# Attention with routed experts on one core: the last three key heads in another order, and the expert tiles listed in two parts

## The edit

The last three key heads are walked for batches 0, 1 and 2 first, then for batch 3 alone, so batches 0 to 2 are complete after step 28 of 0 to 31 and batch 3 after step 31. A third set of attention weights is kept for that. Routing has two parts: blocks that three batches fill in any case (`EARLY` = 9 of the 47 tiles) are listed in a first table, with a row buffer and gathers of their own; the other 38 in a second. The second part (batch 3's logits, choice, places, lists and table) is issued between the tile steps 1 to 6. The one-hot comparisons become wide ones of 128x512 on VectorE, apart from three pairs of tokens' tiles on GpSimd; ScalarE multiplies in the token number. Three of the tile loop's PSUM buffers go from two banks to one. The expert weights are loaded in reverse order, one of them after the last projection; the row of `ff_ln_w` comes by DMA instead of a product.

```diff
+EARLY = ((B - 1) * S * TOPK - E * (P - 1) + P - 1) // P
+ORDER = [(g, b) for g in range(KV - 3) for b in range(B)] + [(g, b) for g in range(KV - 3, KV) for b in range(B - 1)] \
+    + [(g, B - 1) for g in range(KV - 3, KV)]
+TAB = (slice(0, EARLY), slice(EARLY, TILES))
+POOL_BLOCKS, DVE_BLOCKS = (4, 5, 7), (0, 1, 2, 3, 6)
...
             run_steps(pe, step)
-            ranks(0)
-            probT(*last, 1)
-            value(*last, 0)
-            rows_T(1)
...
-            lists(2)
-            counts()
-            lists(3)
-            tables()
+            output(*before(*last))
+            ranks(1)
+            ranks(2)
+            value(*last, 0)
+            probT(*last, 1)
+            counts(0)
+            lists(0)
+            lists(1)
+            value(*last, 1)
+            block_order(0)
+            for n in range(2, NT - 2):
+                lists(n)
+            output(*last)
+            tables(0)
...
                 if not known or 0 <= i < TILES:
                     par = c % 2
+                    if known and i == EARLY:
+                        pe.wait_ge(tab_set, 4)
...
+                    if known and i == 1:
+                        rows_T(3)
...
+                    if known and i == 2:
+                        logits(3)
+                    if known and i == 3:
+                        counts(1)
+                        ranks(3)
...
+                if known and i == 4:
+                    block_order(1)
+                if known and i == 5:
+                    lists(NT - 2)
+                    lists(NT - 1)
+                if known and i == 6:
+                    tables(1)
...
+            def equals(n):
+                if n in (0, NT - 2):
+                    dve.wait_ge(place_set, 1 + n // (NT - 2))
+                if n >= NT - 2:
+                    dve.wait_ge(list_ps, n - NT + 3)
+                dve.tensor_tensor(one_hot[:, n % (NT - 2), 1, :, :], number[:, None, :].to_broadcast([P, TOPK, P]),
+                                  place_f[:, 1, n, :, None].to_broadcast([P, TOPK, P]), ALU.is_equal)\
+                   .then_inc(equal_set, 1)
+                if n not in POOL_BLOCKS:
+                    dve.tensor_tensor(one_hot[:, n % (NT - 2), 0, :, :], number[:, None, :].to_broadcast([P, TOPK, P]),
+                                      place_f[:, 0, n, :, None].to_broadcast([P, TOPK, P]), ALU.is_equal)\
+                       .then_inc(block_dve, 1)
...
             run_steps(dve, step)
+            last = at(STEPS - 1)
+            choose(1)
+            residual(*before(*last))
+            value_lo(*last, 0)
+            gates(0)
+            places(0)
+            equals(0)
+            equals(1)
+            value_lo(*last, 1)
+            use_full()
+            for n in range(2, NT - 2):
+                equals(n)
+            place_blocks(0)
+            list_out(0)
+            tables(0)
+            residual(*last)
+            root_seed(slice(NT - 2, NT), 4)
+            for _ in range(3):
+                root_step(slice(NT - 2, NT))
             rows(3)
...
+                if known and i == 2:
+                    choose(2)
+                if known and i == 3:
+                    use_rest()
+                    places(1)
+                    equals(NT - 2)
+                    equals(NT - 1)
+                if known and i == 4:
+                    gates(1)
+                    place_blocks(1)
+                if known and i == 5:
+                    list_out(1)
+                if known and i == 6:
+                    tables(1)
...
             pool.wait_ge(token_set, 1)
-            pool.wait_ge(rows_in, 16 * (B + 1))
-            for n in range(SLOTS):
+            pool.wait_ge(early_in, 16 * 2 * (B - 1))
+            for n in range(EARLY):
                 rows_of(n)
+            blocks(POOL_BLOCKS[-1])
             pool.wait_ge(acc_in, 16 * (3 + B))
+            AHEAD = EARLY - 1
             for n in range(TILES):
                 add_rows(n)
-                if n + SLOTS < TILES:
-                    rows_of(n + SLOTS)
+                if n == 2:
+                    pool.wait_ge(token_set, 2)
+                    pool.wait_ge(rows_in, 16 * (1 + B))
+                    for k in range(EARLY, n + AHEAD + 2):
+                        rows_of(k)
+                if n > 3 and n + AHEAD < TILES:
+                    rows_of(n + AHEAD)
```

More of the change, by code:

```diff
@@ L51 @@
 ROOT_SEED = 0x5F3759DF
+ORDER = [(g, b) for g in range(KV - 3) for b in range(B)] + [(g, b) for g in range(KV - 3, KV) for b in range(B - 1)] \
+    + [(g, B - 1) for g in range(KV - 3, KV)]
+LAST = [ORDER.index((KV - 1, b)) for b in range(B)]
+STEPS = len(ORDER)
+LOOPED = KV - 4
 def build(nc, small, w3, w2c, b2, xT, xn, rope, mask, attw, expw, out):
@@ L296, in build, with at, before, after @@
         NORM_BANK = (7, 3, 7, 3)
-        ROW_BANK, SMALL_BANK, LIST_BANK, TAB_BANK, FF_BANK = (6, 6, 0, 3), (6, 6, 1, 2), 4, 5, 4
+        ROW_BANK, SMALL_BANK, LIST_BANK, TAB_BANK = (6, 4, 4, 7), (6, 6, 6, 5), 1, (3, 7)
         COUNT_COL, ORDER_COL, TOKEN_COL, EXPERT_COL = 0, 32, 64, 128
         TT_BANK, UP_BANK, AT_BANK, DOWN_BANK = 0, 2, 4, 6
-        FREE_EXPERT = 9
+        TAB = (slice(0, EARLY), slice(EARLY, TILES))
+        FREE_SLOT = 10
         IOTAS = 6
[L304 to L308, removed]
+        def at(n):
+            return n, *ORDER[n], n % B
+        def before(n, g, b, c):
+            if isinstance(n, int):
+                return at(n - 1)
+            return (n - 1, g, b - 1, c - 1) if b else (n - 1, g - 1, B - 1, B - 1)
+        def after(n, g, b, c):
+            if isinstance(n, int):
+                return at(n + 1)
+            return (n + 1, g, b + 1, c + 1) if b < B - 1 else (n + 1, g + 1, 0, 0)
+        def is_step(n, k):
+            return isinstance(n, int) and n == k
         def run_steps(eng, step):
-            for b in range(B):
-                step(0, b, b >= 1, b >= 2, True)
-            with eng.Fori(1, KV - 1) as g:
+            for n in range(B):
+                step(*at(n))
+            with eng.Fori(1, 1 + LOOPED) as g:
                 for b in range(B):
-                    step(g, b, True, True, True)
-            for b in range(B):
-                step(KV - 1, b, True, True, b < B - 1)
+                    step(B * g + b, g, b, b)
+            for n in range(B + B * LOOPED, STEPS):
+                step(*at(n))
+        def proj_weights(g, k):
+            w = slice(k * QKV, (k + 1) * QKV)
+            if isinstance(g, int) and g == KV - 1:
+                return att_q3[:, 0, w], att_q3[:, 1, w]
+            return att_hi[:, g % 2, w], att_lo[:, g % 2, w]
+        def out_weights(g, p):
+            w = slice(p * D, (p + 1) * D)
+            if isinstance(g, int) and g == KV - 1:
+                return att_o3[:, 0, w], att_o3[:, 1, w]
+            w = slice(WQ + p * D, WQ + (p + 1) * D)
+            return att_hi[:, g % 2, w], att_lo[:, g % 2, w]
         def run_tiles(eng, step):
@@ L358, in _ @@
             sp.dma_start(acc[0][0:N, :], xn).then_inc(acc_in, 16)
-            for e in range(FREE_EXPERT, E):
-                load_expert(e)
+            sp.dma_start(ff_line.rearrange("o (k p) -> p (o k)", p=P), small[:, SMALL["ffln"]:SMALL["ffln"] + KD],
+                         allow_slow_non_contiguous=True)\
+              .then_inc(ff_in, 16)
+            for k in range(FREE_SLOT, E):
+                load_slot(k)
+            sp.wait_ge(ff_in, 16)
+            sp.dma_start(ffrow[:, :], ff_line.to_broadcast([P, D])).then_inc(ff_in, 16)
@@ L363, in _ @@
             sp.wait_ge(hl_set, B)
-            with sp.Fori(1, KV) as g:
+            for g in range(1, KV):
                 sp.wait_ge(attwo_split, g)
                 sp.dma_start(att_raw[:, :], attw[g]).then_inc(attw_in, 16)
-                load_expert(g - 1)
-            for e in range(KV - 1, FREE_EXPERT):
-                load_expert(e)
-            for b in range(B):
[L372 to L378, removed]
+                load_slot(g)
@@ new lines, in _, with batch, store_x1, store_h @@
+            for k in range(KV, FREE_SLOT):
+                load_slot(k)
+            def batch(a, b):
+                return a[b * S:(b + 1) * S, :].rearrange("(t p) d -> p t d", p=P)
+            def store_x1(b):
+                sp.wait_ge(x1_set, LAST[b] + 1)
+                sp.dma_start(batch(acc[1], b), y[:, 2 * b:2 * b + 2, :]).then_inc(acc_in, 16)
+            def store_h(b):
+                sp.wait_ge(row_set, b + 1)
+                sp.dma_start(batch(rows_early, b)[:, :, 0:D], pay[:, 2 * b:2 * b + 2, 0:D]).then_inc(early_in, 16)
@@ new lines, in store_gates, with store_rows @@
+            def store_gates(b):
+                sp.wait_ge(gates_set, 1)
+                sp.dma_start(batch(rows_early, b)[:, :, D:], pay[:, 2 * b:2 * b + 2, D:]).then_inc(early_in, 16)
+            def store_rows(b):
+                sp.wait_ge(gates_set, 1 if b < B - 1 else 2)
```

(291 more changed lines are left out.)

445 lines of the change are left out of this document (203 added, 242 removed).

## The computation

```python
# x: (4, 256, 256); y = relu((256*x + sum_s x) * relu(cond @ W3 + b3) @ W2 + b2)
h = rms(y, ln_w)
q, k = rope(h @ wq, h @ wk)             # 32 query heads, 8 key heads of 64
v = h @ wv
o = softmax(causal(q @ k.T / 8)) @ v
x1 = y + o @ wo                         # all 8 key heads are summed here
h = rms(x1, ff_ln_w)
logits = h @ wg                         # 16 experts
topv, topi = top_k(logits, 4); gate = softmax(topv)
moe = sum over the 4 chosen experts e of gate_e * ((silu(h @ w1[e]) * (h @ w3[e])) @ w2[e])
return x + x1 + moe
```

## Where the time went without the edit

| what | us |
|---|---|
| time, median of 3 runs | 595.09 |
| the profiled execution's own time | 596.35 |
| its span in the profile | 594.5 |
| PE busy in the span | 513.5 |
| DVE busy | 305.6 |
| ACT busy | 281.5 |
| POOL busy | 373.4 |
| PE busy from 370 to 420 (50 us) | 21.4 |
| PE busy from 450 to 550 (100 us) | 96.4 |

### One profiled run, no edit

The page is one execution under the profiler, slowest core; times in us unless marked ns, Lnnn a source line. Parts: engine busy times, 40 slices in busy tenths (PEclk is TensorE's granted clock), DMA queues, the critical chain, the costliest instruction groups (busy, mean ns, idle before and its releaser), DMA issues.

```text
span 594.5 us, 11406 instructions
## 1 busy us (share of the span) xinstructions
PE 513.5 (86%) x3275; PEld 372.9 (63%) x3276; DVE 305.6 (51%) x897; ACT 281.5 (47%) x930; POOL 373.4 (63%) x493
## 2 busy tenths in 40 slices
PE   1988999999999999999999956641899999999970
PEld 1775778787878787878787845531455556555540
DVE  6665556565656565656565665774133333333321
ACT  4455666666666666666666653200333323232310
POOL 5117777677677676777776541346387777777760
PEclk9989999999999999999999997755799999999995
DMA  8902020020020200200400000111155555554547
GB/s 291 369 7 94 2 100 1 1 97 0 6 91 0 97 0 0 97 0 12 191 0 2 1 19 1 37 37 62 51 78 87 78 88 77 87 79 84 82 55 221
DMA packets 20350, 39.84 MB, mean 67 GB/s; under 512 B 2546, under 2 KB 15604, under 8 KB 20308
## 3 DMA queue, kind: packets, MB, share of 16 engines
q0 software_dynamic: 9024, 12.71, 13.4%
q1 hardware_dynamic: 11300, 26.81, 12.4%
HBM read 29.74 MB, written 10.82 MB: 68 GB/s over the span
## 4 chain that ended last, share of the span: by engine, by line
PE 79%; DVE 8%; POOL 4%; DMA 4%; issue 2%; ACT 2%; SPq 1%; POOLq 0%; DVEq 0%; ACTq 0%
PE psum L675 15%; PE psum L486 9%; PE psum L512 8%; PE psum L398 8%; PE psum L498 7%; PE psum L400 6%; PE psum L692 6%; PE psum L399 6%; PE psum L460 3%; POOL one_hot L1336 3%; PE psum L479 3%; PE psum L665 2%; PE psum L683 2%; ACT prob L784 1%; DMA acc<-o_sb,token 1%
## 5 line engine op out<-in xcount | busy, mean ns | idle before, releaser
L1306 POOL TENSOR_TENSOR prob<-prob,rinv 128x256 f32<-128x256 f32 (+1 forms) x128 | 103.0, 825 | 72.8 <-DVE rinv L1004 72.8
L784 ACT ACTIVATE prob<-psum,nmax 128x128 f32<-128x128 f32 (+1 forms) x256 | 103.9, 422 | 47.9 <-DVE nmax L997 47.9
L675 PE MATMUL psum<-exp_w,xtT 128*128 x188 | 94.2, 624 | 4.5 <-ACT xtT L874 2.7
L1295 POOL TENSOR_TENSOR rot<-rc,rs_ 128x160 f32<-128x160 f32 x128 | 64.1, 523 | 53.5 <-DVE rs_ L986 52.7
L1357 POOL DMA_INDIRECT acc<-o_sb,token x47 | 74.5, 1586 | 30.9 <-DVE gated L1200 23.1
L997 DVE TENSOR_REDUCE nmax<-psum 128x2 f32<-128x256 f32 (+1 forms) x128 | 65.4, 552 | 28.3 <-PE psum L486 27.9
L1206 DVE TENSOR_TENSOR act_sb<-psum,sil 128x256 f32<-128x256 f32 x47 | 19.9, 424 | 88.6 <-ACT sil L880 88.6
L486 PE MATMUL psum<-kT,qT 64*128 64x128 f32 (+1 forms) x512 | 60.2, 354 | 0.0
L792 ACT ACTIVATE pT<-psum 128x768 f32<-128x768 f32 x64 | 51.8, 809 | 12.3 <-PE psum L498 12.3
L1349 POOL DMA_INDIRECT xt<-rows_out,token x47 | 46.4, 988 | 16.6 <-issue 13.7
L512 PE MATMUL psum<-pT,v_sb 128*64 128x256 f32 (+1 forms) x512 | 56.4, 342 | 0.0
(11 more groups left out here) (167 smaller groups left out, 994.4 us busy)
## 6 DMA issues: line engine op xcount, KB each, us to landing
exp_w<-in_expw SPq DMA_DIRECT2D x16, 768.0 KB, 7.2
att_raw<-in_attw SPq DMA_DIRECT2D x8, 640.0 KB, 3.9
total<-acc SPq DMA_DIRECT2D x8, 256.0 KB, 4.5
rows_out<-pay SPq DMA_DIRECT2D x4, 272.0 KB, 2.2
xTs<-in_xT SPq DMA_DIRECT2D x4, 256.0 KB, 4.4
acc<-y SPq DMA_DIRECT2D x4, 256.0 KB, 2.5
res<-total SPq DMA_DIRECT2D x4, 256.0 KB, 3.0
xt<-rows_out,token POOLq DMA_INDIRECT x47, 2.8
```

The lines of the kernel that those rows point to most:

```text
L675: mm = pe.matmul(psum[:, UP_BANK + par, :], xtT[:, par, k, :], exp_w[:, bass.ds(e, 1), 0:2, k, :], start=k == 0, stop=k == KD - 1)
L784: ins = act.activation(prob[:, p, h, c], psum[:, S_BANK + h, c], ACT.Exp, bias=nmax[:, p, t, h:h + 1], accum_out=rsum[:, p, t, h:h + 1])
L1306: ins = pool.tensor_tensor(pr, pr, rinv[:, p, t, :, None].to_broadcast([P, 2, w]), ALU.mult)
```

## Measured

Change in run time: -3.2%.

The changed kernel takes 574.46 us (median of 6 runs, 572.46 to 577.5) against 594.88 us (6 runs, 588.84 to 595.48): ratio 0.9678, 95% interval 0.9641 to 0.9716, so 19 us faster within 17 to 21. The profiled execution took 577.03 us, its span is 575.0 us.

A forecast was written before the change was run, and what follows sets the result against it. TensorE was taken to bound attention and the tile loop, a VectorE and GpSimd chain the stretch between. First product 37 us earlier, about 8 us given back, net 29 us: 566 us, range 554 to 578.

The forecast's parts named there:

- 37 us earlier: Start of the first expert product, between attention and tile loop: about 382 us in place of 419.
- Places of three batches at about 366 us: Routing behind attention: places of three batches ready some 6 us ahead of where the first batch had them.
- About 10 us from places to tokens: Routing before the gather: ten wide VectorE comparisons, 6.3 us, plus about 4 us of attention's residue; tokens at 376 or 377.
- 5.7 us from tokens to first product: From the token table through the gather to the first expert product: claimed to stay at 5.7 us.
- Given back is about 8 us: First tiles: batch 3's routing adds some 4 us in tiles 1 to 6, the late second table a 1-5 us bubble.
- Tile loop keeps its 3.24 us a tile: Tile loop behind the first expert product: claimed to run at an unchanged 3.24 us a tile.
- The strongest way to no gain: First ten tiles: in-order engine waits stretch each from 3.24 to over 6 us, late second table adds a stall: 590 us.

## Looking back

### Why the prediction was right about the end and wrong about its terms

The main cause: the routing chain between attention and the expert products became short. From the last attention step to the first expert product it takes 43.2 us in place of 71.6. Three batches now get their choices, places and lists in one pass (one set of places at 376.6 us, where four came one behind another from 372.5 to 406.2), and the fourth batch's part runs between the first products. No single part carries the 19 us. Undoing the hiding of the fourth batch's part alone left 580.4 us, undoing the order of the heads, with the routing calls that hang on it, 577.7, and giving the old kernel the wide comparisons alone brought 591.3. On the stretch of 28.4 us these are 12.3, 6.2 and 3.5 us; two were taken out of the new kernel and one put into the old, so they need not add up. Some 6 us are left over. The one pass may be behind them. So may constants of the routing and the row of `ff_ln_w`, on which VectorE spent 2.8 us of the old kernel's last step (347.8 to 350.6 us, on its chain); the new one builds the constants at 68 us. Neither was run alone, so their shares are not shown.

- **Direction and mechanism: right.** I forecast an earlier first product, because the table no longer waits for the last batch, and a faster kernel: 566 us, range 554 to 578; 574.5 came.
- **"37 us earlier": this term was mis-sized; it measured 20.4.** I had the tokens at 376 or 377 us and the first product at 382; they came at 390.8 and 398.9. Three steps of the sum failed.
  - *Places of three batches at about 366 us.* They came at 376.6. I took the last attention steps to be as fast as before; the last one starts 8.0 us later, and the other 2.6 us no run takes apart. The new order needs head 7's projection weights two steps sooner, and TensorE waited for GpSimd to split them: half a step took 8.42 us in place of 4.95, and 4.96 once the split was issued one step earlier. Of the 3.5 us more, 1.9 were the wait; behind it the granted clock was 0.51 for 3.4 us, and in another run with the same order, where it stayed at 1.00, half the step took 6.89. And in step 30 an output product, which waits for VectorE (1.3 us), stands ahead of the projection: 3.2 us more in half a step. With the old order of heads the six steps up to the last took 5.1 us less.
  - *About 10 us from places to tokens.* It took 14.2. The list products share TensorE's queue with attention's last products: VectorE stood idle for 2.8 us between its comparisons until the last value product was through, and the last output product took 2.7 us ahead of the table's. They run at a granted clock of 0.50 there, the lower of its two levels (1.2 and 2.4 GHz); in the 10 us from 370, ahead of it, PE was busy for 5.5. That the clock is low is told by the Trainium skill as the default which activity lifts (TensorE: Matmul & The Clock Gate, What's actually happening); the trace agrees, with 0.50 in this stretch and 0.95 from 399 to 429 us, once the products run.
  - *5.7 us from tokens to first product.* It took 7.9, counted alike from the end of the tokens' instruction: tile 1's gather, which stands ahead of the first product, landed in 4.97 us, not 2.78, beside the stores of three batches' rows, which start at the same moment. With the table's products ahead of the last output product and these stores moved ahead, the first product came 4.9 us sooner behind the last step, and the kernel took 570.3 us.
- **"Given back is about 8 us": the cost came, 6 us of it, but the end shows only 1.** From the first product to tile 9's, the first from the second table, it took 35.6 us, where nine tiles of 3.24 us are 29.2 and the kernel before took 29.5. The bubble is part of it: TensorE waited 1.7 us for tile 9's gather, and the product behind that ran at half clock (3.49 us in place of 1.72). Not all of the wait is the second table's. Its tokens were written by 424.8 us, but GpSimd issued the gather at 425.9, behind an add that had waited for the first add to land. Issuing the fourth batch's routing ahead of the first tile took 27.1 us for the same nine tiles, 8.5 less.
- **"Tile loop keeps its 3.24 us a tile": this failed, and in my favour.** From tile 9's product to the end it took 140.6 us, where the kernel before takes 145.8. With the hiding undone it took 140.7, with the order of heads undone 140.7, and in the old kernel with the wide comparisons 145.4; so it comes from another part of the change. The PSUM buffers of one bank and the new order of gathers and adds are candidates, and no run tried either. So the net from first product to end is 0.8 us (176.1 against 175.3), by two things that cancel and not because little was given back. It was luck: the first product came 17 us later than I had it, the loop gave 7 us of that back, and the end fell into the range for that reason. The loop ran at 3.02 us a tile from 440 to 488 us (two rows of the chain below) and at about 3.2 later. Why the same products take 1.72 us there and 1.78 to 1.98 later, at a granted clock of 1.00, I can't say.

```profile
440.23 0.22 PE psum L759 x2
...
443.25 0.22 PE psum L759 x2
```

- **The strongest way to no gain, over 6 us for each of the first ten tiles:** it didn't come. First product to tile 9's took 35.6 us, 4.0 us a tile.

### What to carry to other kernels

When work is moved into another stage's shadow, read again what that stage itself waits for: the reordering gained 6 us behind attention and paid 4 to 5 us in attention's own last steps. Price a hidden chain by the whole of it, with what the stage that hides it loses: 12 us were hidden here, and 8 of them came back in the loop's first nine tiles. In an in-order queue put the short product that opens the next stage ahead of the long one that nobody waits for yet, and keep bulk stores away from the first gathers; these two moves were worth 4 us.

### What the hardware showed that I had not expected

GpSimd and VectorE slow one another. GpSimd's comparison took 604 ns on average before. In the changed kernel, where it makes the block comparisons of three of the eight 128-token tiles, the first eight took 810 ns on average: VectorE's wide ones run beside some of them, and single ones took from 590 to 1,632 ns. With the old order of heads, where VectorE's wide ones fill 6.4 of the 8.9 us that these eight take, it was 1,122 ns, and they were on the chain. The other way round, a VectorE operation on 128x2 numbers that takes 160 ns took 962 ns while GpSimd was normalising. From the groups by line of the changed kernel (375 to 395 us), its source view of VectorE's line, and its timelines:

```profile
L1546 POOL TENSOR_SCALAR one_hot<-number,place_f 128x128 f16<-128x128 f16 x8 | 6.4, 810 | 7.7 <-DVE place_f L1225 7.7
```

```profile
L1180 DVE TENSOR_TENSOR nt<-nt,var x9: 160/163/962, 337.4 to 394.8; 128x2 f32<-128x2 f32 x6, 128x4 f32<-128x4 f32 x3
```

```profile
341.70 1.61 POOL L1515 TENSOR_TENSOR prob<-prob,rinv 128x256 f32<-128x256 f32 x2 [2.52 <-DVE rinv L1127]
...
342.36 0.96 DVE L1180 TENSOR_TENSOR nt<-nt,var 128x2 f32<-128x2 f32 x1
```

VectorE's operation ends at 343.32, as GpSimd's second one does at 343.31. The Trainium skill says that a VectorE instruction with two SBUF inputs contends with a GpSimd instruction that reads SBUF (SBUF — State Buffer, Who interferes with whom), and that the one that starts first holds the ports that they share while the other is blocked (SBUF: two separate sides, on the same page). The trace agrees: GpSimd's second instruction, 1,039 ns long, had started at 342.27, 0.09 us ahead of VectorE's, whose 962 ns end with it. So comparisons that are moved from one of these engines to the other can buy less than their times alone say, where both engines still make some. It isn't why the wide comparisons alone brought only 2.6 us, since GpSimd made none in that run.
